# A batched four-layer network on one core: scores of four heads on four row groups, mask by selection, squares on ScalarE, context loaded to its place

## The diff under test

The scores of a head become a multiplication over that head's 32 rows alone, of `ct` with `XNT`, each head into a PSUM bank of its own, the same four banks for every unit; the masked queries and their ScalarE work go. The future tokens are set to 1e30 by one selection on GpSimd, in place of an addition of a constant matrix. The squares of the heads move from VectorE to ScalarE, and the mean of the squares becomes a stage of its own one tick later. The context is loaded by its own DMA straight into its places in `vaug`, in runs of 32 numbers, in place of a load and a copy on GpSimd. The three loads have separate semaphores, the lags after the heads grow by one, and all 32 units are written out (`head=B`) where a loop of two units stood. The constants `future` and `head_of4` and their making in the first phase go.

```diff
+        scores_at = R.psum[:, 0:NH, 0:P]
...
+        def pair_count(u, d):
+            return (u // 2 + 1) * 16 if isinstance(u, int) else u * 8 + (16 - 8 * d)
...
                 def load(u, d, g):
-                    wait(sp, s_sc, u - 1)
-                    wait(sp, s_v, u - 1)
+                    wait(sp, s_sc, NH * (u - 1))
+                    sp.dma_start(ct[:, d, :], row(A["ctxT"], u)).then_inc(s_ct[d], 16)
                     wait(sp, s_mbm, u - 1)
-                    sp.dma_start(ct[:, d, :], row(A["ctxT"], u)).then_inc(s_in[d], 16)
-                    sp.dma_start(cn[:, d, :], row(A["ctx"], u)).then_inc(s_in[d], 16)
                     src = scratch.ap()[u, :] if isinstance(u, int) else \
                         scratch.ap()[bass.ds(u, 1), :].rearrange("a n -> (a n)")
-                    sp.dma_start(mb[:, d, :], src.partition_broadcast(P)).then_inc(s_in[d], 16)
-                run_ticks(sp, B, 1, [(load, 0)])
-
-            def inputs(eng, u, d):
-
-                n = (u // 2 + 1) * 48 if isinstance(u, int) else u * 24 + (48 - 24 * d)
-                eng.wait_ge(s_in[d], n)
+                    sp.dma_start(mb[:, d, :], src.partition_broadcast(P)).then_inc(s_mb[d], 16)
+                    wait(sp, s_hp, u - 1)
+                    sp.dma_start(vaug[:, d, :, 0:HD], by_head(row(A["ctx"], u))).then_inc(s_cn[d], 16)
+                sp.wait_ge(s_ones, 1)
+                run_ticks(sp, B, 1, [(load, 0)], head=B)
 
             @block.gpsimd
             def _(pool):
                 nc.gpsimd.memset(vaug[:, :, :, :], 1.0).then_inc(s_ones, 1)
-                pool.wait_ge(s_ones, 1)
                 pool.wait_ge(s_rms, 1)
 
-                def prepare(u, d, g):
-                    inputs(pool, u, d)
-                    wait(pool, s_hp, u - 1)
-                    nc.gpsimd.tensor_tensor(vaug[:, d, :, 0:HD], cn[:, d, :].rearrange("p (h e) -> p h e", h=NH),
-                                            R.ones[:, :].rearrange("p (h e) -> p h e", h=NH), ALU.mult) \
-                        .then_inc(s_v, 1)
+                def hide_future(u, d, g):
+                    pool.wait_ge(s_mb[d], pair_count(u, d))
                     wait(pool, s_dT, u - 1)
-                    nc.gpsimd.tensor_tensor(mbm[:, d, :].rearrange("p (h t) -> p h t", h=NH),
-                                            mb[:, d, :].rearrange("p (h t) -> p h t", h=NH),
-                                            bcast_mid(R.future[:, :], NH), ALU.add).then_inc(s_mbm, 1)
+                    nc.gpsimd.affine_select(out=by_head(mbm[:, d, :]), in_=by_head(mb[:, d, :]), compare_op=ALU.is_ge,
+                                            fill=1e30, base=0, pattern=[[0, NH], [1, P]], channel_multiplier=-1) \
+                        .then_inc(s_mbm, 1)
+
+                def root(u, d, g):
+                    pool.wait_ge(s_vv, u + 1)
+                    wait(pool, s_l1, 2 * (u - 1))
+                    nc.gpsimd.tensor_tensor(rr[:, d, :], vv[:, d, :], R.minus_half[:, 0:NH], ALU.pow) \
+                        .then_inc(s_rr, 1)
...
-                run_ticks(pool, B, 1, [(prepare, 0), (scale_heads, 2), (root, 2), (lambda u, d, g: norm.root(pool, u, d), 3)])
+                run_ticks(pool, B, 1, [(hide_future, 0), (root, 3), (lambda u, d, g: norm.root(pool, u, d), 4),
+                                       (scale_heads, 2)], head=B)
...
                 def weigh(u, d, g):
-                    dve.wait_ge(s_sc, u + 1)
+                    dve.wait_ge(s_sc, NH * (u + 1))
                     dve.wait_ge(s_dT, u + 1)
                     wait(dve, s_hp, u - 1)
-                    nc.vector.scalar_tensor_tensor(out=cT[:, d, :], in0=R.bank[d][:, 0:NH * P], scalar=INV,
-                                                   in1=dT[:, d, :], op0=ALU.mult, op1=ALU.mult).then_inc(s_cT, 1)
+                    V.scalar_tensor_tensor(out=by_head(cT[:, d, :]), in0=scores_at, scalar=INV,
+                                           in1=by_head(dT[:, d, :]), op0=ALU.mult, op1=ALU.mult).then_inc(s_cT, 1)
 
                 def heads(u, d, g):
                     dve.wait_ge(s_hp, u + 1)
-                    hp = R.bank[2 + d][:, 0:NH * (HD + 1)].rearrange("p (h e) -> p h e", h=NH)
-                    link = Chain(dve, s_l0, 4, u)
-
-                    link(nc.vector.scalar_tensor_tensor(out=den[:, d, :].unsqueeze(2), in0=hp[:, :, HD:HD + 1],
-                                                        scalar=1e-6, in1=cols(floor_n, u, NH).unsqueeze(2),
-                                                        op0=ALU.add, op1=ALU.max))
-                    link(nc.vector.reciprocal(den[:, d, :], den[:, d, :]))
-                    hv = hn[:, d, :].rearrange("p (h e) -> p h e", h=NH)
-                    nc.vector.tensor_tensor(hv, hp[:, :, 0:HD], bcast_last(den[:, d, :], HD), ALU.mult) \
+                    hp = by_head(R.bank[4 + d][:, 0:NH * (HD + 1)])
+                    link = Chain(dve, s_l0, 2, u)
+                    link(V.scalar_tensor_tensor(out=den[:, d, :].unsqueeze(2), in0=hp[:, :, HD:HD + 1], scalar=1e-6,
+                                                in1=cols(floor_n, u, NH).unsqueeze(2), op0=ALU.add, op1=ALU.max))
+                    link(V.reciprocal(den[:, d, :], den[:, d, :]))
+                    wait(dve, s_sq, u - 1)
+                    wait(dve, s_scaled, u - 1)
+                    V.tensor_tensor(by_head(hn[:, d, :]), hp[:, :, 0:HD], bcast_last(den[:, d, :], HD), ALU.mult) \
                         .then_inc(s_hn, 1)
-                    dve.wait_ge(s_hn, u + 1)
-                    link(nc.vector.tensor_tensor(sq[:, d, :], hn[:, d, :], hn[:, d, :], ALU.mult))
-                    link(nc.vector.tensor_reduce(ss[:, d, :], sq[:, d, :].rearrange("p (h e) -> p h e", h=NH),
-                                                 AX.X, ALU.add))
-                    nc.vector.tensor_scalar(vv[:, d, :], ss[:, d, :], 1.0 / HD, 1e-6, ALU.mult, ALU.add) \
-                        .then_inc(s_vv, 1)
+
+                def mean_square(u, d, g):
+                    dve.wait_ge(s_sq, u + 1)
+                    wait(dve, s_rr, u - 1)
+                    V.tensor_reduce(ss[:, d, :], by_head(sq[:, d, :]), AX.X, ALU.add).then_inc(s_squares, 1)
+                    dve.wait_ge(s_squares, u + 1)
+                    V.tensor_scalar(vv[:, d, :], ss[:, d, :], 1.0 / HD, 1e-6, ALU.mult, ALU.add).then_inc(s_vv, 1)
...
-                                      (lambda u, d, g: norm.normalise(dve, u, d), 4)])
+                V.tensor_scalar(R.rms[:, :], R.rms[:, :], 1.0, None, ALU.add).then_inc(s_rms, 1)
+                run_ticks(dve, B, 1, [(weigh, 1), (mean_square, 3), (heads, 2), (residual, 4),
+                                      (lambda u, d, g: norm.normalise(dve, u, d), 5)], head=B)
 
             @block.tensor
             def _(pe):
                 def scores(u, d, g):
-                    inputs(pe, u, d)
-                    pe.wait_ge(s_qm, u + 1)
-                    wait(pe, s_cT, u - 1)
-                    nc.tensor.matmul(R.bank[d][:, 0:NH * P], ct[:, d, :], qm[:, d, :], start=True, stop=True) \
-                        .then_inc(s_sc, 1)
+                    pe.wait_ge(s_ct[d], pair_count(u, d))
+                    wait(pe, s_cT, u)
+                    for h in range(NH):
+                        r = slice(HD * h, HD * h + HD)
+                        nc.tensor.matmul(R.bank[h][:, 0:P], ct[r, d, :], R.XNT[r, u, :], start=True, stop=True) \
+                            .then_inc(s_sc, 1)
...
+                        mm = nc.tensor.matmul(R.bank[4 + d][:, h * (HD + 1):(h + 1) * (HD + 1)],
...
-                run_ticks(pe, B, 1, [(scores, 0), (values, 1), (lambda u, d, g: norm.transpose(pe, u, d), 5)])
+                run_ticks(pe, B, 1, [(scores, 0), (values, 1), (lambda u, d, g: norm.transpose(pe, u, d), 6)], head=B)
...
-                def mask_q(u, d, g):
-
-                    wait(act, s_sc, u - 1)
-                    for h in range(NH):
-                        ins = nc.scalar.activation(qm[:, d, h * P:(h + 1) * P], row(R.XNT, u), ACT.Identity,
-                                                   scale=R.head_of4[:, h, 0:1])
-                    ins.then_inc(s_qm, 1)
-
-                run_ticks(act, B, 1, [(mask_q, 0), (decay, 0), (lambda u, d, g: norm.store(act, u, d), 6)])
+                def square(u, d, g):
+                    act.wait_ge(s_hn, u + 1)
+                    wait(act, s_squares, u - 1)
+                    nc.scalar.activation(sq[:, d, :], hn[:, d, :], ACT.Square).then_inc(s_sq, 1)
+
+                run_ticks(act, B, 1, [(decay, 0), (square, 2), (lambda u, d, g: norm.store(act, u, d), 7)], head=B)
...
-        R.bank = [ctx.enter_context(nc.psum_tensor(f"bank{i}", [P, 512], F32)) for i in range(8)]
-        R.ident, R.upto, R.future, R.ones = sb("ident", P), sb("upto", P), sb("future", P), sb("ones", P)
+        R.psum = ctx.enter_context(nc.psum_tensor("psum", [P, 8, 512], F32))
```

(53 more changed lines are left out.)

## The computation

```python
def _mlstm_head(q, k, v, ig, fg, eps=1e-06):
    s, dh = q.shape
    log_f = jax.nn.log_sigmoid(fg)
    cs = jnp.concatenate([jnp.zeros((1, 1), log_f.dtype), jnp.cumsum(log_f, axis=0)], axis=0)
    neg = jnp.asarray(-0.7 * jnp.finfo(cs.dtype).max, cs.dtype)
    log_d = jnp.where(jnp.tri(s, dtype=bool), (cs - cs.T)[1:, 1:] + ig.T, neg)
    m = jnp.max(log_d, axis=-1, keepdims=True)
    d = jnp.exp(log_d - m)
    c = q @ (k.T / jnp.sqrt(dh)) * d
    n = jnp.maximum(jnp.sum(c, axis=-1, keepdims=True), jnp.exp(-m))
    return c / (n + eps) @ v
...
var = jnp.mean(jnp.square(h.astype(jnp.float32)), axis=-1, keepdims=True)
h = (h * jax.lax.rsqrt(var + 1e-06)).astype(h.dtype) * (1.0 + rms_scale)
```

## The kernel as it stood

| | value |
|---|---|
| median of 3 runs | 1961.87 us (1957.24 to 1965.38) |
| the profiled execution: its own time, its span | 1960.35 us, 1958.6 us |
| busy over the span: PE, DVE, ACT, POOL | 1682.2, 1291.2, 1074.4, 932.7 us |
| first and last load of `m_mb` in the changed phase, from the span's start | 70.7 and 202.7 us |
| last store of that phase to `XNT` | 221.55 us |
| ScalarE's idle time before the decay's exponentials, waiting for `m_mbm` | 55.2 us, 31 times |

### One profiled run, no edit

One profiled execution on the slowest core, in us unless ns is written; L12 is line 12 of the kernel. 1 busy time (PEld: TensorE's weight loads), 2 busy tenths in 40 slices (PEclk: granted clock), 3 DMA queues, 4 the chain that ended last, 5 costly groups with the idle time before them and its releaser, 6 DMA issues. The chain is left out here.

```text
span 1958.6 us, 48656 instructions
## 1 busy us (share of the span) xinstructions
PE 1682.2 (86%) x14909; PEld 1344.1 (69%) x14909; DVE 1291.2 (66%) x3775; ACT 1074.4 (55%) x3606; POOL 932.7 (48%) x1084
## 2 busy tenths in 40 slices
PE   5688567999999998388489999899958999888999
PEld 4555345888888887388366666778845555567888
DVE  3388787566666664224568888577737989866555
ACT  1466213766767665055277777344437777753443
POOL 5488543333333332364366665233369888722220
PEclk9999999999999998599689999799978999988999
DMA  7133115997000001022100000000000000000000
GB/s 265 58 91 92 33 51 77 129 128 75 0 0 0 0 0 44 27 73 77 40 10 9 9 8 8 1 1 1 1 14 18 15 16 15 11 5 1 13 13 20
DMA packets 132438, 70.96 MB, mean 36 GB/s; under 512 B 46192, under 2 KB 122880, under 8 KB 131936
## 3 DMA queue, kind: packets, MB, share of 16 engines
q1 hardware_dynamic: 129824, 64.32, 16.4%
q0 software_dynamic: 2496, 5.13, 0.8%
HBM read 43.24 MB, written 26.18 MB: 35 GB/s over the span
## 5 line engine op out<-in xcount | busy, mean ns | idle before, releaser
L1284 ACT ACTIVATE a_prob<-bank,a_neg_max 128x128 f32<-128x128 f32 x1024 | 281.9, 423 | 35.6 <-DVE a_neg_max L1063 35.1
L908 ACT ACTIVATE a_prob<-bank,a_neg_max 128x128 f32<-128x128 f32 x512 | 180.7, 379 | 126.3 <-DVE a_neg_max L829 126.3
L1063 DVE TENSOR_REDUCE a_neg_max<-bank 128x4 f32<-128x512 f32 x256 | 164.2, 684 | 75.6 <-PE bank L1188 75.6
L1198 PE MATMUL bank<-ident,a_prob 128*128 128x128 f32 x1024 | 164.7, 285 | 35.0 <-DVE a_probT L1070 26.1
L885 POOL TENSOR_TENSOR a_prob<-a_prob,a_rden 128x512 f32<-128x512 f32 x128 | 130.6, 1040 | 124.0 <-DVE a_rden L867 123.9
L1032 POOL TENSOR_TENSOR a_qk_rstd<-a_qk_var,minus_half 128x32 f32<-128x32 f32 x32 | 173.7, 5429 | 27.7 <-DVE a_normed L1101 26.6
L1198 PEld LDWEIGHTS bank<-ident,a_prob 128*128 128x128 f32 x1024 | 114.6, 143 | 72.8 <-ACT a_prob L1284 35.0
L172 POOL TENSOR_TENSOR a_ln_rstd<-a_ln_var,minus_half 128x1 f32<-128x1 f32 x96 | 53.2, 554 | 219.4 <-DVE a_ln_var L167 219.4
L829 DVE TENSOR_REDUCE a_neg_max<-bank 128x4 f32<-128x512 f32 x128 | 82.5, 687 | 102.3 <-PE bank L744 99.1
L1996 DVE TENSOR_TENSOR mlp_wact<-mlp_act,mlp_choice 128x512 f32<-128x512 f32 x128 | 88.7, 693 | 92.9 <-PE bank L1805 92.5
L1839 ACT ACTIVATE mlp_sil<-bank 128x512 f32<-128x512 f32 x128 | 76.6, 599 | 122.9 <-DVE mlp_act L1989 86.3
(11 more groups left out here) (380 smaller groups left out, 4626.3 us busy)
## 6 DMA issues: line engine op xcount, KB each, us to landing
expert_rows<-a_zeros SPq DMA_DIRECT2D x16, 1088.0 KB, 15.8
m_mb<-running_max_rows SPq DMA_DIRECT2D x32, 256.0 KB, 3.3
f_w<-in_experts SPq DMA_DIRECT2D x64, 64.0 KB, 1.8
a_cv<-in_ctxT SPq DMA_DIRECT2D x64, 64.0 KB, 1.8
mlp_x_slot<-expert_rows SPq DMA_DIRECT2D x46, 64.5 KB, 2.1
mlp_w<-in_f_w1b SPq DMA_DIRECT2D x8, 258.0 KB, 4.2
X<-in_x SPq DMA_DIRECT2D x4, 512.0 KB, 4.9
ctxT<-in_ctxT SPq DMA_DIRECT2D x1, 2048.0 KB, 10.5
```

Of the source, the lines that this page charges most:

```text
L908: ins = nc.scalar.activation(prob[:, h, odd, i * P:(i + 1) * P], R.bank[2 + odd][:, i * P:(i + 1) * P], ACT.Exp, bias=neg_max[:, odd, i:i ...
L1063: V.tensor_reduce(neg_max[:, q, :], sc, AX.X, ALU.max, negate=True).then_inc(s["maxed"], 1)
L1198: mm = T.transpose(R.bank[TURN_BANK][:, i * P:(i + 1) * P], prob[:, d, q, i * P:(i + 1) * P], R.ident[:, :])
L1284: ins = nc.scalar.activation(prob[:, d, q, i * P:(i + 1) * P], R.bank[2 + q][:, i * P:(i + 1) * P], ACT.Exp, bias=neg_max[:, q, i:i + 1])
```

## On the chip

The edit saved 1.3% of the run time.

The changed kernel took 1936.68 us as the median of four runs (1933.18 to 1940.12); the kernel before took 1963.51 us beside it. The ratio is 0.9869, with a 95% interval of 0.9839 to 0.9898, so the change saves 26.8 us by the medians and 25.7 us by the ratio. The profiled execution took 1940.12 us, the slowest of the four.

What follows compares the result with a forecast made beforehand. VectorE, fullest at 3.0 us a unit, plus 0.6 us of waits gives a period of about 3.6 us; 0.72 us less over 32 units saves 23 us, less 1 or 2 us of drain: 1940 us, range 1927 to 1956 us.

Steps and rivals of the forecast that it cites:

- three engines as about equally full: Changed phase before the edit: TensorE, VectorE and GpSimd busy 3.8, 3.7 and 3.7 us of a 4.32 us unit.
- the one that is relieved least: Changed phase: VectorE, fullest after the change with 3.0 us a unit, against GpSimd 2.65 and TensorE about 2.6 us.
- 0.6 us of waits: Changed phase, per unit: waits between the engines stay near 0.6 us, since scores with one bank set await the previous weighing.
- The floor of TensorE: TensorE in the changed phase: 3.8 us of work a unit before the change, read from 17.59 busy us in 20.
- 3.0 us of work: VectorE in the changed phase: falls from 3.7 to 3.0 us a unit by losing the squares.
- the forecast's 3.6 us: Period of a unit in the changed phase: about 3.6 us, 0.72 us less than the 4.32 us before.
- 1 or 2 us for a longer drain: End of the changed phase: one more lag in the drain gives back 1 or 2 us of the gain.
- 0.68 us a unit for the squares: VectorE in the changed phase: the squares' 0.68 us a unit go away when they move to ScalarE.
- the mask's 0.6 us: GpSimd in the changed phase: the mask falls from 1.25 to about 0.64 us a unit when made by selection.
- 2.6 us a unit: TensorE in the changed phase: work falls from 3.8 to about 2.6 us a unit with the new scores.
- The eight score instructions: TensorE, per unit: eight short instructions over 32 rows overlap and take 0.6 to 1.0 us, replacing two of 1137 ns.
- The slower ending: TensorE scores: without overlap eight take 2.3 us; 0.5 us more per unit gives about 1978 us; chance of slower 0.06.

## Review

### Why the prediction was right, and where its reasons were not

The prediction was 1940 us with a range of 1927 to 1956 us, and 1936.68 us was measured. The main cause of the gain is the shorter mask on GpSimd, the operation that sets the future tokens to 1e30. In the kernel before, with its 32 units written out in place of a loop (1959.81 us, no gain in itself), the mask by selection alone brought the time to 1943.57 us. That is 16.2 us, or 0.0078 of the 0.0131 by which the whole change lowers the ratio; the period, the time from one unit's mask to the next one's, went from 4.23 to 3.78 us. On the same base the scores alone (1962.02 us) and the squares alone (1959.09 us) gave nothing. The rest, 0.0046 of the ratio or 7 to 9 us, came only when the parts stood together: without the new scores the changed kernel took 1948.76 us, and without the squares on ScalarE 1952.24 us. Parts can also hinder: with the old scores, the kernel that has all the rest of the change (1948.76 us) ended its phase 6.7 us later than the one with the mask alone. What the context's own load is worth was not tried alone.

The forecast took three engines as about equally full, let the one that is relieved least set the new period, and added 0.6 us of waits that it held fixed. The floor of TensorE was right: with the mask alone its work is unchanged, the forecast had read 3.8 us for it, and the fall stopped at 3.78 us with TensorE busy 19.64 of 20 us. The fixed waits were wrong: by them the mask alone, which relieves neither TensorE nor VectorE in the forecast's books, would have brought nothing, and it brought the larger part of the gain.

For VectorE the forecast had 3.0 us of work and 0.6 us of waits. The changed kernel has a period of 3.47 us with VectorE busy 18.37 of 20 us, that is 3.19 us of work and 0.28 us of waits. Waits 0.3 us too high and work 0.2 us too low leave 0.13 us of the forecast's 3.6 us, times 32 some 4 us, about the distance from 1940 to 1936.68 us; the forecast's 1 or 2 us for a longer drain, which did not come, and the kernel before, beside it at 1963.51 and not at 1961.87 us, nearly cancel. That two errors of opposite sign nearly cancel is luck, and no run shows that VectorE alone sets the 3.47 us.

The step of the forecast that failed is what made VectorE full. It booked 0.68 us a unit for the squares as work that goes away. Their work is 0.29 us; the rest was waiting for GpSimd's mask, which the busy time counts as work. In the written-out kernel before, the mask ran from 152.19 to 153.44 us, and the squares, started at 152.63, ended at 153.59. With the squares alone moved to ScalarE, another elementwise operation on VectorE, the scaling by the root, rose from 0.29 to 1.31 us in the median, and the time stayed. With the mask alone shortened, the squares fell from 0.96 to 0.40 us in the median. So the mask's 0.6 us, which the forecast booked to GpSimd alone, shortened VectorE's list as well. How much of the 16.2 us came that way and how much through GpSimd's own shorter list no run separates; in the trace of the written-out kernel each waits for the other, GpSimd 0.24 us for VectorE's variance and VectorE for the end of the mask. The sum came out near because the change shortened the mask together with moving the squares. Part of the wait is still there: in the changed kernel the scaling lasts 0.36 us in the mean, with 0.28 us at its shortest.

The Trainium skill says in the page "SBUF — State Buffer", section "Who interferes with whom", that a VectorE instruction with two SBUF inputs contends with a GpSimd instruction that reads SBUF, and that whoever is first has the shared pair for the whole instruction. The trace agrees: 0.96 us for squares of 0.29 us, started 0.44 us after a mask of 1.25 us. They end 0.15 us after the mask, less than the 0.29 us that they need, so by this profile they were held almost, and not quite, to the mask's recorded end. The same section says that a `tensor_scalar` can contend too, when it runs in a mode with two ports; with the squares put back on VectorE the `tensor_scalar` that makes the mean square, 0.17 us at its shortest, lasted 0.62 us in the median, beside the mask, which agrees if it ran so, and no run here shows in which mode it ran.

TensorE was sized too low: 2.6 us a unit were forecast, and 18.03 of 20 us in a period of 3.47 us are 3.1 us. The eight score instructions were right at 0.81 us, in the forecast's 0.6 to 1.0 us. What was missing is overlap: before, TensorE's pieces (scores, multiplication by the context, transpose) added to 2.07 + 1.76 + 0.45 = 4.28 us and filled 3.8 us, and now 0.81 + 1.92 + 0.45 = 3.18 us fill 3.1 us. The second and third piece before, 50 to 400 us:

```profile
L536 PE MATMUL bank<-m_vaug,m_cT 128*128 128x33 f32 x256 | 56.3, 385 | 0.6 <-DVE m_cT L485 0.6
...
L188 PE MATMUL bank<-ident,m_ln_xn 128*128 128x128 f32 x32 | 14.6, 456 | 4.9 <-DVE m_ln_xn L181 4.4 <-ACT XNT L197 0.5
```

The page "TensorEngine Tiling (Array Packing)", section "Key Properties", of the Trainium skill says that different tiles can execute loads and multiplications in parallel, and the overlap of the eight score instructions agrees; it also says that a change of tiling mode drains TensorE, which would fit the lost overlap, but no run here separates that.

The slower ending, that the row groups would not overlap, did not come, as the 0.81 us show. The 1 or 2 us that a longer drain should return did not show: from the last mask's start to the last store's it was 13.3 us before and 13.0 us after.

### What to carry to other kernels

An elementwise operation on VectorE that lasts several times its shortest instance may be waiting, and its duration is then not what moving it saves: look for the GpSimd instruction that ends with it. Here shortening that one brought 16.2 us, and moving the held operation nothing. In a pipeline with several engines near their limits, add the parts of a change one at a time to a common base, and not only take them out of the end: the new scores and the squares on ScalarE cost some 15 and 19 us of the whole time (15.5 and 10.8 us in the phase) when they were taken out, and gave nothing when they were put in alone. A high busy share is not yet a limit: in the written-out kernel before VectorE showed 18.52 of 20 us, but a good part of that was squares that waited, and taking them off it changed nothing.

### What the runs showed beyond that

Which operation of VectorE pays for the collision with the mask depends on which one the order of the lists sets beside it: the wait sat in the squares (0.96 us), then in the scaling by the root (1.31 us), then in a 128x4 operation (0.62 us). An operation that reads one input from PSUM was not held: in the written-out kernel `m_hn` took 0.29 us in every unit, in 28 of 32 of them beginning within a mask:

```profile
152.19 1.25 POOL L461 TENSOR_TENSOR m_mbm<-m_mb,future 128x512 f32<-128x512 f32 x1
...
152.31 0.29 DVE L498 TENSOR_TENSOR m_hn<-bank,m_den 128x128 f32<-128x128 f32 x1
...
L498 DVE TENSOR_TENSOR m_hn<-bank,m_den x32: 291/292/293, 84.4 to 215.0; 128x128 f32<-128x128 f32 x32
```

The changed kernel has a new wait: the loads of the running maxima, which take 3.4 us in the median and up to 5.4 us to land, held GpSimd for 22.0 us in 23 of 32 units (the view of waits, 70 to 205 us of the changed kernel). That this limits the phase was not tried.

```profile
POOL m_mbm L449 <- DMA m_mb<-running_max_rows: 22.0, 23, 4.7
```

From the end of the changed phase to the end of the span the eight profiled executions took between 1732.5 us (1950.9 - 218.4, scores alone) and 1743.5 us (1950.2 - 206.7, squares on VectorE), though none of the edits touches those phases. What causes these 11 us is open; differences of a few us between kernels here are better read from the phase than from the whole time.
